# Splitting the K/V projection of the fourth attention over two stages, and giving its scores four PSUM banks and its jobs one

**Profile.** How to read it: one execution, slowest core, us unless ns; L and a number is a source line. 1 busy time by engine, 2 the same in 40 slices (tenths; PEclk the granted TensorE clock), 3 DMA queues, 4 the chain that set the end, 5 groups by cost and what they waited for, 6 DMA issues and landing times. The chain is left out here.

```text
span 3368.2 us, 48589 instructions
## 1 busy us (share of the span) xinstructions
PE 2570.0 (76%) x15414; PEld 1784.3 (53%) x15414; DVE 1525.5 (45%) x5312; ACT 1090.0 (32%) x2399; POOL 620.0 (18%) x738
## 2 busy tenths in 40 slices
PE   3776239999568689699999999788999249997232
PEld 3555227777434345356656665566888226654122
DVE  5897602222334444333333333320111368887887
ACT  3443001111079601144444444233222025554131
POOL 0000030000322000044444444421000311111000
PEclk8898569999789889899999999989999669999555
DMA  2111142221121100100000000035555200000000
GB/s 72 44 46 38 43 139 88 91 77 50 41 78 59 60 0 0 65 7 9 9 9 9 5 9 5 26 130 175 168 191 169 67 22 7 9 9 26 0 0 22
DMA packets 62541, 174.90 MB, mean 52 GB/s; under 512 B 13531, under 2 KB 32760, under 8 KB 52952
## 3 DMA queue, kind: packets, MB, share of 16 engines
q1 hardware_dynamic: 52344, 148.58, 13.3%
q0 software_dynamic: 10080, 24.79, 2.3%
HBM read 143.98 MB, written 29.36 MB: 51 GB/s over the span
## 5 line engine op out<-in xcount | busy, mean ns | idle before, releaser
L2225 PE MATMUL L_ffne_up<-L_ffne_xT,L_ffne_wu 128*128 128x280 f32 (+1 forms) x1696 | 407.0, 399 | 23.0 <-DVE L_ffne_xT L2151 15.5
L2225 PEld LDWEIGHTS L_ffne_up<-L_ffne_xT,L_ffne_wu 128*128 128x128 f32 x1696 | 325.4, 193 | 95.0 <-ACT L_ffne_hT L2138 16.9
L1094 DVE TENSOR_REDUCE L_xattn_least<-L_xattn_s 112x1 f32<-112x375 f32 x256 | 128.4, 543 | 440.3 <-PE L_xattn_s L1234 440.3
L950 POOL TENSOR_SCALAR L_xattn_p<-L_xattn_p,L_xattn_rec 112x375 f32<-112x375 f32 x256 | 313.1, 1230 | 0.0
L2211 PE MATMUL L_ffne_dn<-L_ffne_wd,L_ffne_hT 128*128 128x256 f32 (+1 forms) x1312 | 288.0, 379 | 1.6 <-issue 1.6
L1244 PEld LDWEIGHTS L_xattn_pt<-ident,L_xattn_p 112*125 112x125 f32 x1536 | 189.6, 189 | 149.1 <-issue 88.0
L2211 PEld LDWEIGHTS L_ffne_dn<-L_ffne_wd,L_ffne_hT 128*128 128x128 f32 (+1 forms) x1312 | 240.8, 184 | 44.7 <-issue 2.4
L1244 PE MATMUL L_xattn_pt<-ident,L_xattn_p 112*125 112x112 f32 x1536 | 237.3, 290 | 7.5 <-POOL L_xattn_p L950 7.4
L1111 DVE COPY L_xattn_pt<-L_xattn_pt 125x336 f32<-125x336 f32 x512 | 232.7, 495 | 6.5 <-PE L_xattn_pt L1244 6.2
L1037 ACT ACTIVATE L_xattn_p<-L_xattn_s,L_xattn_least 112x375 f32<-112x375 f32 x256 | 145.8, 570 | 188.4 <-DVE L_xattn_least L1094 188.4
L1037 ACT ACTIVATE L_xattn_p<-L_xattn_ssb,L_xattn_least 112x375 f32<-112x375 f32 x256 | 153.9, 602 | 158.7 <-DVE L_xattn_least L1100 141.3
(11 more groups left out here) (331 smaller groups left out, 4214.7 us busy)
## 6 DMA issues: line engine op xcount, KB each, us to landing
L_ffne_wd<-in_L_ffn_down SPq DMA_DIRECT2D x29, 1024.0 KB, 4.8
L_ffne_wu<-in_L_ffn_up SPq DMA_DIRECT2D x21, 1024.0 KB, 5.6
L_ffne_wu<-in_L_ffn_up SPq DMA_DIRECT2D x8, 2048.0 KB, 7.8
fa_ctxT<-in_ctxT SPq DMA_DIRECT2D x16, 375.0 KB, 6.3
fa_rows<-in_ctx_rows SPq DMA_DIRECT2D x16, 375.0 KB
ta_kT<-in_ctxT SPq DMA_DIRECT2D x16, 375.0 KB
ta_ctxr<-in_ctx_rows SPq DMA_DIRECT2D x16, 375.0 KB
L_xattn_ctxT<-in_ctxT SPq DMA_DIRECT2D x16, 375.0 KB, 3.0
```

The source lines that it names most:

```text
L950: p = pool.tensor_scalar(p_sb[:, head % RP, :], p_sb[:, head % RP, :], rec[:, h, head:head + 1], None, ALU.mult)
L1094: dve.tensor_reduce(low, s, AX.X, ALU.min).then_inc(low_done, 1)
L2225: m = pe.matmul(up_ps[s % RING][k][:, 0, 0:RH], wu[:, h, c, k * FF + f * 128:k * FF + (f + 1) * 128], xT[:, h, c, q * RH:(q + 1) * RH], st ...
```

**Old kernel.**

- time, median of 3 runs: 3369.88 us (3369.05 to 3370.32)
- the profiled execution: 3369.9 us, span 3368.2 us
- `route` of the third expert layer, last result of K/V: 2305.8 us from the span's start
- `combine` of that layer: first gather issued, square root, end: 2644.7, 2689.0 and 2727.5 us
- first and last scores of the fourth attention: 2744.3 and 3090.3 us
- TensorE, VectorE, ScalarE, GpSimd busy over the span: 76%, 45%, 32%, 18%

**Reference program.**

```python
def _L2_ffn_ref(hidden_states, router_w, router_b, w1, b1, w2, b2, ln_w, ln_b):
    logits = flat @ router_w.T + router_b
    topk_vals, topk_idx = jax.lax.top_k(logits, 2)
    topk_w = jax.nn.softmax(topk_vals, axis=-1)
    for e in range(8):
        cw = jnp.sum(jnp.where(topk_idx == e, topk_w, 0.0), axis=-1)
        y = jax.nn.gelu(flat @ w1[e].T + b1[e], approximate=False)
        y = y @ w2[e].T + b2[e]
        out = out + y * cw[:, None]
    out = out.reshape(b, s, h) + hidden_states
    return _layernorm(out, ln_w, ln_b)

def _L3_xattn_ref(query, key, value, mask, Wq, bq, Wk, bk, Wv, bv, Wo, bo):
    q, k, v = query @ Wq.T + bq, key @ Wk.T + bk, value @ Wv.T + bv   # 16 heads of 16
    scores = jnp.einsum('bhqd,bhkd->bhqk', q, k) / jnp.sqrt(jnp.float32(D_K))
    scores = jnp.where(mask[:, None, :, :] == 0, jnp.float32(-1000000000.0), scores)
    attn = jax.nn.softmax(scores, axis=-1)
    ctx = jnp.einsum('bhqk,bhkd->bqhd', attn, v).reshape(B, S, D_MODEL)
    return ctx @ Wo.T + bo

x = x + _L2_ffn_ref(_layernorm(x), ...)
x = x + _L3_xattn_ref(_layernorm(x), ctx_1024, ctx_1024, mask, ...)
```

**Patch.** K and V of batches 0 to 7 are still made in `route` (`ROUTED = 8`); those of 8 to 15 are made in `combine`, on TensorE and ScalarE, with their own load of the weights and of the context, and ScalarE's square root for the normalization stands behind them in its program. In the narrow attention the scores have four banks (NS) and the jobs one (NJ), the sums of products one. Scores of a pair wait for the minimum of the pair before the last one, a job waits for the reader of the job just before it. The probabilities are transposed four heads behind (LT) and multiplied by V eight behind (LP), at pairs 0, 4, 8 and 12 where it was 2, 6, 10 and 14. The x job moves from slot 14 to slot 0 and serves the next batch where it was the one after, y moves from slot 10 to 12, the division by the sums from pair 6 to 8, the residual from pair 10 to 14, and the copy of the products from head 2 to 6. The wide form keeps its numbers.

```diff
--- before.py
+++ after.py
@@ -806,13 +806,14 @@
         slots = [[K[0]], [K[1]], [K[2]], [K[3]], [K[4]], [K[5], K[6]], [K[7]], [], [Q[0]], [Q[1]], [Y],
                  [V[0]], [V[1], V[2]], [V[3]], [V[4], V[5]], [X]]
     else:
-        slots = [[], [], [], [], [Q[0]], [], [Z], [], [], [], [Y], [], [], [], [X], []]
+        slots = [[X], [], [], [], [Q[0]], [], [Z], [], [], [], [], [], [Y], [], [], []]
     order = [j for jobs in slots for j in jobs]
-    LT = 4 if wide else 2
-    LP = 6
+    LT = 4
+    LP = 6 if wide else 8
     RP = 8
+    NS, NJ = (2, 2) if wide else (4, 1)
     J = len(order)
-    assert J % 2 == 0
+    assert J % NJ == 0
 
     def head_at(n):
 
@@ -856,10 +857,10 @@
         p_sb = sb("p", [S, RP, SK])
         pt_sb = sb("pt", [KP, RP, KT, S])
         onT = sb("onT", [128, OC, S])
-        job_ps = [core.banks(ctx, f"{n_}job{i}", 1) for i in range(2)]
-        s_ps = [core.banks(ctx, f"{n_}s{i}", 1) for i in range(2)]
+        job_ps = [core.banks(ctx, f"{n_}job{i}", 1) for i in range(NJ)]
+        s_ps = [core.banks(ctx, f"{n_}s{i}", 1) for i in range(NS)]
         pt_ps = [core.banks(ctx, f"{n_}pt{i}", 1) for i in range(2)]
-        o_ps = core.banks(ctx, n_ + "o", 2)
+        o_ps = core.banks(ctx, n_ + "o", 2 if wide else 1)
 
         w_in, ctx_in, std_done, setup, chain = sem("w_in"), [sem("c0"), sem("c1")], sem("std"), sem("setup"), sem("chain")
         out = {t: sem(t + "_out") for t in "kqvxyz"}
@@ -878,11 +879,11 @@
         def exists(b):
             return not isinstance(b, int) or 0 <= b < NB
 
-        OF = {"x": 2, "k": 1, "q": 1, "v": 1, "y": -1, "z": -1}
+        OF = {"x": 2 if wide else 1, "k": 1, "q": 1, "v": 1, "y": -1, "z": -1}
 
         def wait_bank(pe, kind, i, turn):
 
-            at = order.index((kind, i)) - 2
+            at = order.index((kind, i)) - NJ
             while True:
                 if at < 0:
                     at, turn = at + J, turn - 1
@@ -891,7 +892,7 @@
                 k, n = order[at]
                 if exists(turn + OF[k]):
                     break
-                at -= 2
+                at -= NJ
             after(pe, done[k], made(k, turn + OF[k], n))
 
         def behind(b, head, lag):
@@ -903,7 +904,8 @@
             run("x", 0, -2, 0, 0)
             for kind, i in K + Q + V:
                 run(kind, i, -1, 0, 0)
-            run("x", 0, -1, 1, 1)
+            if wide:
+                run("x", 0, -1, 1, 1)
 
         def slot_jobs(run, b, h, head, kinds):
             for kind, i in slots[head]:
@@ -989,7 +991,7 @@
 
                 def job(kind, i, turn, b, h):
                     act.wait_ge(out[kind], made(kind, b, i))
-                    ps = job_ps[order.index((kind, i)) % 2]
+                    ps = job_ps[order.index((kind, i)) % NJ]
                     if kind == "k":
                         after(act, s_out, (b - 1) * H)
                         r = act.activation(kt_sb[:, h, i, :], ps[:, 0, 0:SK], ACT.Copy)
@@ -1033,7 +1035,7 @@
                 def exponential(b, h, head):
                     act.wait_ge(low_done, b * H + head + 1)
                     after(act, t_out, b * H + head - RP + 1)
-                    src = s_ps[head % 2][0:S, 0, 0:SK] if wide else ssb[:, head % 4, :]
+                    src = s_ps[head % NS][0:S, 0, 0:SK] if wide else ssb[:, head % 4, :]
                     act.activation(p_sb[:, head % RP, :], src, ACT.Exp, bias=least[:, h, head:head + 1],
                                    scale=-1.0, accum_out=sums[:, h, head:head + 1]).then_inc(exp_done, 1)
 
@@ -1043,7 +1045,7 @@
                         slot_jobs(job, b, h, head, "kqvx")
                         exponential(b, h, head + 1)
                         slot_jobs(job, b, h, head + 1, "kqvx")
-                        if head == (LP if wide else 2) and exists(b - 1):
+                        if head == 6 and exists(b - 1):
                             take_o(b - 1, NO - 1)
                         if wide and head == 8 + LP:
                             take_o(b, 0)
@@ -1088,7 +1090,7 @@
                 def lowest(b, h, head):
 
                     dve.wait_ge(s_out, b * H + head + 1)
-                    s = s_ps[head % 2][0:S, 0, 0:SK]
+                    s = s_ps[head % NS][0:S, 0, 0:SK]
                     low = least[:, h, head:head + 1]
                     if wide:
                         dve.tensor_reduce(low, s, AX.X, ALU.min).then_inc(low_done, 1)
@@ -1118,11 +1120,11 @@
                     after(dve, out["y"], b)
                     dve.tensor_tensor(onT[:, :, :].rearrange("p c s -> p (c s)"),
                                       o_sb[:, :, :].rearrange("p c s -> p (c s)"),
-                                      job_ps[order.index(Z) % 2][:, 0, 0:OC * S], ALU.mult).then_inc(done["z"], 1)
+                                      job_ps[order.index(Z) % NJ][:, 0, 0:OC * S], ALU.mult).then_inc(done["z"], 1)
 
                 def residual(b, h, ch):
                     dve.wait_ge(out["y"], b + 1)
-                    y = job_ps[order.index(Y) % 2][0:S, 0, 0:D]
+                    y = job_ps[order.index(Y) % NJ][0:S, 0, 0:D]
                     if wide:
                         r = dve.scalar_tensor_tensor(out=core.xs[:, h, :], in0=y, scalar=gate[0:S, 1:2],
                                                      in1=bias_y[:, :], op0=ALU.mult, op1=ALU.add)
@@ -1150,9 +1152,9 @@
                                 take_pt(at, h if head >= LT else 1 - h, t)
                         if pair == 2 and not wide and not opening:
                             invert(b - 1, 1 - h, 0, H)
-                        if pair == 6 and not wide and not opening:
+                        if pair == 8 and not wide and not opening:
                             divide(b - 1)
-                        if pair == 10 and not opening:
+                        if pair == (10 if wide else 14) and not opening:
                             residual(b - 1, 1 - h, c)
                         if pair == 12 and exists(b + 2):
                             normalize(b + 2, h)
@@ -1224,14 +1226,14 @@
                         else:
                             pe.wait_ge(q_ready, b + 1)
 
-                    after(pe, exp_done if wide else low_done, b * H + pair)
+                    after(pe, exp_done if wide else low_done, b * H + pair + 2 - NS)
                     for n in (pair, pair + 1):
                         r = half(n)
                         if wide:
                             q, k = qt[r, h, n // 2, :], kt_sb[r, h, n // 2, :]
                         else:
                             q, k = qbd[r, h, n // HG, n % HG // 2, :], keys.kt[r, b, n // HG, :]
-                        m = pe.matmul(s_ps[n % 2][0:S, 0, 0:SK], q, k, start=True, stop=True)
+                        m = pe.matmul(s_ps[n % NS][0:S, 0, 0:SK], q, k, start=True, stop=True)
                     m.then_inc(s_out, 2)
 
                 def turn_p(b, h, head):
@@ -1296,7 +1298,7 @@
                         body(b, b % 2)
                 for head in range(LT):
                     turn_p(NB - 1, 1, H + head - LT)
-                for head in range(10 if wide else 12, H, SIDE):
+                for head in range(10 if wide else 8, H, SIDE):
                     products(NB - 1, 1, head)
                 if not wide:
                     job("z", 0, NB, NB - 1, 1)
@@ -1684,6 +1686,9 @@
                         m.then_inc(dn_out, 1)
 
 
+ROUTED = 8
+
+
 class KeysValues:
 
 
@@ -1692,9 +1697,10 @@
         self.kt = core.sb(ctx, pre + "_kt", [128, NB, DC, SK])
         self.v = core.sb(ctx, pre + "_v", [KP, NB, KT, D])
 
-    def open(self, core, ctx):
-
-        pre = self.pre + "kv_"
+    def open(self, core, ctx, stage, first, end):
+
+        pre = self.pre + "kv" + stage
+        self.first, self.end = first, end
         self.wk, self.wv = core.sb(ctx, pre + "wk", [128, DC, D]), core.sb(ctx, pre + "wv", [128, DC, D])
         self.bk = core.sb(ctx, pre + "bk", [128, DC])
         self.ctxT = core.sb(ctx, pre + "ctxT", [128, 2, DC, SK])
@@ -1710,15 +1716,16 @@
 
     def load(self, sp, ins, b):
         n = len(self.parts)
-        after(sp, self.out, (b - 1) * n)
+        after(sp, self.out, (b - self.first - 1) * n)
         sp.dma_start(self.ctxT[:, b % 2, :, :], ins["ctxT"][b]).then_inc(self.ctx_in[b % 2], 16)
 
     def project(self, pe, b):
 
         h, n = b % 2, len(self.parts)
-        pe.wait_ge(self.ctx_in[h], (b - h) * 8 + 16)
+        turn = b - self.first
+        pe.wait_ge(self.ctx_in[h], turn // 2 * 16 + 16)
         for i, (kind, part) in enumerate(self.parts):
-            after(pe, self.done, b * n + i - 1)
+            after(pe, self.done, turn * n + i - 1)
             ps = self.ps[i % 2]
             if kind == "k":
                 for c in range(DC):
@@ -1735,7 +1742,7 @@
 
         n = len(self.parts)
         for i, (kind, part) in enumerate(self.parts):
-            act.wait_ge(self.out, b * n + i + 1)
```

(26 more changed lines are left out.)

**After the run.** Run time stayed within half a per cent, up by 0.13%.

The changed kernel takes 3375.8 us where the kernel before took 3371.2 us in the same comparison (medians of 29 runs each). The ratio is 1.0013 with a 95% interval of 1.0008 to 1.0019: slower by 0.13%, where 3343 us was forecast. The profiled executions have spans of 3372.9 and 3368.2 us, so the traces show the same 4.7 us.

The account below looks back on a forecast made before the run. K/V ended route before, the scatters after; K/V and the square root bound combine, TensorE the narrow attention. A barrier parts the stages, so terms add: -19.5 + 6.5 - 14 = -27, giving 3343 us, range 3326 to 3360 us.

Parts of the forecast that it names:

- `route` ends when the scatters have landed, 19.5 us earlier: Route stage: with eight batches of K/V less, the scatters set the end at about 2286 us, 19 to 20 us fewer.
- `combine` gives back 6.5 us, because ScalarE's square root stands behind eight batches of K/V: Combine stage: K/V takes 44 us after the weights land, so the normalization starts 6 to 7 us later.
- Attention: four score banks take TensorE's waits for the minima away: Narrow attention, before the scores: the waits for VectorE's minimum, 21.4 us in 250 or 30 us in 346, go away.
- Half of that comes back at the transposes, leaving 15 us: Narrow attention: two transpose banks, emptied only after the minima, bring part of the wait back; half, 15 us, taken as gain.
- The longer tail costs 1 to 2 us: End of the narrow attention: the longer tail takes 1 to 2 us off the 15 us gain.
- If the kernel became slower, it would be by the single job bank, whose jobs wait for the reader of the job before: Narrow attention: 0.7 us wait per job, no gain at scores: attention 45 us longer, 3402 us; chance of slower 0.05.

**Why the prediction was wrong.**

The forecast was 3343 us, 27 us less than before; the kernel became 0.13% slower (1.0008 to 1.0019). The main cause: in the narrow attention VectorE does the residual of a batch in one block of 2.3 us, now at pair 14, which is light for TensorE (scores and transposes alone, 1.66 us); TensorE then stands 1.3 to 1.9 us before the transposes of pair 2, whose two banks VectorE has not emptied, in 14 of the 16 batches, and in 8 of them the pause is followed by TensorE at 1.2 GHz for some 3 to 4 us. With the 1.1 us of statistics of that block moved to a place where VectorE stood idle, and nothing else changed, the kernel took 3347.0 us, 0.72% less than before, and its attention was 17 us shorter than before from the first to the last scores.

- **`route` ends when the scatters have landed, 19.5 us earlier.** The mechanism was right. It measured 17.4 us: the issue of the last scatter ends at 2283.6 us, 0.4 us later than before, and the next stage's first load comes 7.0 us behind that. In the kernel before, that load came 2.2 us behind the last result of K/V, so some 4.8 us are left for the landing (an estimate), where the sum had taken 3.
- **`combine` gives back 6.5 us, because ScalarE's square root stands behind eight batches of K/V.** The mechanism and the 44 us of the eight batches were right; the size of the start was off. K/V was taken to begin some 5 us after the stage and began 9.8 us after its first load was issued, since the wait that ended last was for the context, which is loaded behind the weights. Measured: 10.2 us. The two terms together are -7.2 us in the trace, not -13, and with this split alone the kernel took 3364.5 us, 0.19% less than before (0.10% to 0.28%).
- **Attention: four score banks take TensorE's waits for the minima away.** Right: 28.3 us in 49 waits became none, and a light pair fell from 2.03 to 1.66 us.
- **Half of that comes back at the transposes, leaving 15 us.** This is the step that failed. The forecast named the place (two transpose banks that VectorE empties only after the minima) and the cause (the residual bunched in a light pair), and then set its size by a guess of one half. The size can be added up from durations. Counted from the start of pair 14's scores, VectorE begins after 0.9 us and then needs 1.9 us for the minima and copies of that pair, 2.3 for the residual, 1.0 for the next two minima and 0.5 for the first copy, 6.6 us in all. TensorE is at the transposes of pair 2 after 1.66 + 2.67 + 0.89 = 5.2 us. That makes a pause of 1.4 us; 1.5 and 1.9 us were measured, in turns. Pair 2 is 1.6 and 2.0 us longer for it, which is nearly all of the 1.9 us a batch (21.4 us in 250 us of the steady part) that the banks save. Steady batches take 21.7 and 22.1 us at the full clock, against 22.0 before.
- **Nothing was set aside for TensorE's clock.** This is the second step that failed: a term left out. Before, TensorE's idle time lay in 49 waits of at most 1.1 us, 28.3 us together, and the granted clock of the steady attention was 1.00. With 23.3 us in 15 waits of up to 1.9 us it was 0.94 to 0.97 from 2762 to 3050 us. With TensorE kept busy in that pause by matmuls that nothing uses, which shorten no chain, the clock was 1.00 and the kernel took 3363.9 us, 11 us less than the changed one. The Trainium skill, "TensorE: Matmul & The Clock Gate", section "HAM oscillation — how this bites in real kernels", describes a loop in which a pause in every turn lets the clock fall each time, so that the return to full speed is paid in every turn. This trace agrees in part: the clock fell behind 8 of 14 pauses and not behind each, at 1.49 us every time, and the pauses, at 1.3 to 1.9 us, are shorter than the waits of 3 to 5 us in the page's example.
- **The longer tail costs 1 to 2 us.** It cost 6.0 us (17.9 us from the last scores to the next stage, 11.9 before). Four heads are left to transpose and eight to multiply, the residual of batch 14 now stands ahead of the last copies, TensorE stands 1.74 us behind it, and it falls to the low clock there (0.68 on average over 16 us, where it was 1.00 before): the reciprocals' matmuls take 2.05 us instead of 1.12 and the output projection 3.42 instead of 1.95, 2.4 us together. With the statistics moved, the tail was 14.5 us; with the pause of pair 2 filled, which does nothing to the tail's own pause, it was 17.0.
- **If the kernel became slower, it would be by the single job bank, whose jobs wait for the reader of the job before.** The kernel did become slower, by another way: in the attention of the changed kernel TensorE's waits are those before the transposes, and one of 2.7 us at the start; none is for the reader of a job.

The sum as measured: -7.2 for the split; in the attention +5.9 from the first to the last scores (8 falls of the clock cost 11.9; all else together gives back 6.0, most of it in the first two batches, which have no pause) and +6.0 in the tail; +4.7 us in all. That the falls of the clock and the block of VectorE at pair 14 are the causes was shown by runs, the second by moving half of the block. That the other half, the two additions, makes the pauses of 0.5 and 0.9 us that stay then is an inference, and the whole residual back at its old pair was not run. How the tail's other 3.6 us divide was not tried, and the late start of K/V in `combine` was read from the trace alone.

**What to carry to other kernels.**

When buffers let one engine run ahead, find the next resource that ties it to the other (here two transpose banks, emptied in the other's program order), and compare the two engines' work pair by pair between those ties. Here the longest block of VectorE, set against the lightest stretch of TensorE, gave the pause; averages of busy time (here 318 and 281 of 346 us) hide it. Waits that are no more in sum can cost more in long pieces than in short ones (here 23.3 us in 15 against 28.3 us in 49), since TensorE's clock fell behind 8 of the 14 longest; cut such a block and put its free part where that engine idles.

**What the runs showed of the hardware.**

- Pauses of TensorE of 1.3 to 1.9 us inside otherwise busy batches were followed by the low clock in 8 of 14 batches, and then TensorE ran below full clock for some 3 to 4 us (0.97, 0.50 and 0.68 of full speed in three stretches of 2 us). Equal pauses went both ways. Behind the first of these two pauses of 1.89 us in the changed kernel the clock stayed at 1.00, behind the second it was 0.50 from 2916 to 2918 us:

```profile
2869.19 0.96 PE L1246 MATMUL L_xattn_pt<-ident,L_xattn_p 112*125 112x112 f32 x6 [1.89 <-DVE L_xattn_pt L1113]
...
2914.52 0.96 PE L1246 MATMUL L_xattn_pt<-ident,L_xattn_p 112*125 112x112 f32 x6 [1.89 <-DVE L_xattn_pt L1113]
```

- Pauses of up to 1.1 us (before), 0.9 us (statistics moved) and 0.8 us (pause filled) left the clock of the steady part at 1.00. The Trainium skill, "TensorE: Matmul & The Clock Gate", section "What's actually happening", says that the chip's watch over the engine's activity runs freely and is not aligned to the program; that equal pauses end differently fits it.
- Sixteen instructions of 64 columns a batch whose result nothing uses (1.15 us), put into the pause, made the changed kernel 11 us faster (3363.9 us).
